# An attention loop over four engines with its per-substep order rearranged, together with loads, small products and slot counting in earlier stages

## What was changed

In `attend`: PE does the transposes first, then z, then the scores, and the product with the values last; ACT copies the turned tokens and z first, and does all eight exponentials at the end of its substep, not around z; DVE takes the maxima at the end of its substep, and moves the two norms (e3, e4) from its front to behind z's second low part. The split of the normed tokens into two parts moves from POOL (two operations ahead of four transposes) to the eviction (two transposes, then a copy on ACT and a subtraction on DVE). In `embed`, sixteen weight loads are issued by ACT at the start, three of the small products are made ahead of the token loop, and the lag of the norms goes from 7 to 5. In `attend_linear`, the second norm moves from DVE to ACT, the slots are counted with one scan, and the scatter follows 14 steps behind, not 16. The diff, cut:

```diff
@@ -236,12 +235,13 @@
-    LAG = 7
-    FIRST_LOAD = 2
+    LAG = 5
+    PAIR = 2
...
+            for dst, src in early_loads:
+                act.dma_start(dst, src).then_inc(k.fold_in, 16)
...
-    SCATTER_LAG = 16
+    SCATTER_LAG = 14
...
@@ -741,22 +773,20 @@
...
                 dve.wait_ge(sorting, n)
-                dve.tensor_copy(next_slot[:, 0, :], next_slot[:, GS, :]).then_inc(sorting, 1)
-                for i in range(GS):
-                    dve.wait_ge(sorting, n + 1 + i)
-                    dve.tensor_tensor(next_slot[:, i + 1, :], next_slot[:, i, :], counts[:, 1, i, :], ALU.add
-                                      ).then_inc(sorting, 1)
-                dve.wait_ge(sorting, n + 1 + GS)
-                dve.tensor_tensor(place, counts[:, 0, :, :], next_slot[:, 0:GS, :], ALU.add).then_inc(sorting, 1)
-                dve.wait_ge(sorting, n + 2 + GS)
+                dve.tensor_tensor_scan(k.ends.rearrange("p e s -> p (e s)"), keep_going.rearrange("p e s -> p (e s)"),
+                                       totals.rearrange("p e s -> p (e s)"), 0.0, ALU.mult, ALU.add).then_inc(sorting, 1)
...
+                if live(t, 8, SEQS):
+                    s, r = t - 8, (j - 2) % 4
+                    act.wait_ge(shift_set, s + 1)
+                    act.activation(e2[:, s, :], H[:, s, :], ACT.Identity, bias=shift[:, r:r + 1],
+                                   scale=rs[:, 1, r, :]).then_inc(written, 1)
...
@@ -1050,15 +1080,6 @@
-                q, r = seq_ahead(g, c, 1)
-                if q is not None:
-                    pool.wait_ge(ln3[4], q + 1)
-                    wait(pool, t3_in, q - 1)
-                    pool.sem_inc(k.paced)
-                    pool.tensor_copy(e3s[:, r % 2, 0, :].bitcast(F32R), e3[:, r % 2, :]).then_inc(split, 1)
-                    pool.wait_ge(split, 2 * q + 1)
-                    pool.tensor_tensor(e3s[:, r % 2, 1, :], e3[:, r % 2, :], e3s[:, r % 2, 0, :], ALU.subtract
-                                       ).then_inc(split, 1)
@@ -1075,20 +1096,21 @@
...
-                if on(n):
-                    e, zz = et[:, slot], z[half]
-                    for odd in range(2):
...
-                        pe.matmul(o, e[:, AH, cols], low, start=False, stop=True).then_inc(s_in[odd], 1)
+                q, r = seq_ahead(g, c, 2)
+                if q is not None:
+                    pe.wait_ge(ln3[4], q + 1)
+                    wait(pe, t3_out, q)
+                    wait(pe, t4_out, 2 * seqs_until(g, c - 6))
+                    for i in range(2):
+                        mm = pe.transpose(bank[6][:, S * i:S * (i + 1)], e3[:, r % 2, P * i:P * (i + 1)], k.ident)
...
                 if on(n, -HG, N - HG):
                     src = et[:, (slot + half) % 2]
@@ -1104,34 +1126,20 @@
...
-                q, r = seq_ahead(g, c, 2)
-                if q is not None:
-                    pe.wait_ge(split, 2 * q + 2)
-                    wait(pe, t3_out, q)
-                    wait(pe, t4_out, 2 * seqs_until(g, c - 6))
-                    for i in range(4):
-                        mm = pe.transpose(bank[6][:, S * i:S * (i + 1)],
-                                          e3s[:, r % 2, i // 2, P * (i % 2):P * (i % 2) + P], k.ident)
...
-                if on(n - 1):
-                    pe.wait_ge(vz_out, n)
...
+                if on(n):
+                    e, zz = et[:, slot], z[half]
...
+                        o = bank[odd][:, :].rearrange("p (a b) -> p a b", a=HP)
+                        high, low, b = (zz[:, i, odd, :, cols] for i in range(3))
+                        wait(pe, exped[odd], n)
...
+                        pe.matmul(o, e[:, AH, cols], low, start=False, stop=True).then_inc(s_in[odd], 1)
                 wait(pe, added, min(n - 2, N) if isinstance(n, int) else n - 2)
...
+                if on(n - 1):
+                    pe.wait_ge(vz_out, n)
...
@@ -1164,18 +1182,20 @@
...
-                for i in (0, 2, 1, 3, 4):
-                    if i in (0, 1):
-                        if on(n):
-                            act.wait_ge(maxed[i], n + 1)
-                            wait(act, pv_in, n - 1)
-                            for p in range(HP):
-                                a = HP * i + p
-                                ins = act.activation(probs[:, par, a, :], bank[i][:, S * p:S * (p + 1)], ACT.Exp,
-                                                     bias=neg[:, par, a:a + 1], accum_out=sums[:, par, a:a + 1])
-                            ins.then_inc(exped[i], 1)
-                    elif on(n, -HG, N - HG):
-                        i = {2: 2, 3: 0, 4: 1}[i]
+                q, r = seq_ahead(g, c, 2)
+                if q is not None:
+                    act.wait_ge(t3_in, q + 1)
+                    wait(act, s_in[1], n - j)
+                    act.copy(et[:, r // HG, AH:BH + 1, S * j:S * (j + 1)],
+                             bank[6][:, 0:2 * S].rearrange("p (a b) -> p a b", a=2)).then_inc(t3_high, 1)
+                q, r = seq_behind(g, c, 4)
...
+                for i in (2, 0, 1):
+                    if on(n, -HG, N - HG):
                         zz, two = z[1 - half], slice(2 * j, 2 * j + 2)
...
-                q, r = seq_ahead(g, c, 2)
-                if q is not None:
-                    act.wait_ge(t3_in, q + 1)
-                    wait(act, s_in[1], n - j)
-                    act.copy(et[:, r // HG, :, S * j:S * (j + 1)],
...
-                if on(n - 1):
-                    act.wait_ge(pv_in, n)
...
+                if on(n - 2):
+                    act.wait_ge(pv_in, n - 1)
+                    wait(act, back_in, n - 3)
...
+                if on(n):
+                    for i in range(2):
+                        act.wait_ge(maxed[i], n + 1)
+                        wait(act, pv_in, n - 1)
+                        for p in range(HP):
+                            a = HP * i + p
+                            ins = act.activation(probs[:, par, a, :], bank[i][:, S * p:S * (p + 1)], ACT.Exp,
+                                                 bias=neg[:, par, a:a + 1], accum_out=sums[:, par, a:a + 1])
+                        ins.then_inc(exped[i], 1)
...
@@ -1214,27 +1231,27 @@
...
-                if on(n):
+                if on(n - 1):
+                    was = c - 1
                     for odd in range(2):
-                        dve.wait_ge(s_in[odd], n + 1)
...
-                        dve.tensor_reduce(neg[:, par, HP * odd:HP * (odd + 1)],
-                                          bank[odd][:, :].rearrange("p (a b) -> p a b", a=HP),
-                                          X, ALU.max, negate=True).then_inc(maxed[odd], 1)
-                q, r = seq_ahead(g, c, 1)
+                        dve.wait_ge(exped[odd], n)
+                    dve.reciprocal(rec[:, 1 - par, :], sums[:, 1 - par, :]).then_inc(recip, 1)
+                    dve.wait_ge(recip, n)
...
+                q, r = seq_ahead(g, c, 2)
...
+                    dve.wait_ge(t3_high, q + 1)
+                    dve.tensor_tensor(et[:, r // HG, AL:BL + 1, S * j:S * (j + 1)],
+                                      bank[6][:, 0:2 * S].rearrange("p (a b) -> p a b", a=2),
+                                      et[:, r // HG, AH:BH + 1, S * j:S * (j + 1)], ALU.subtract
+                                      ).then_inc(t3_out, 1)
...
@@ -1255,24 +1272,31 @@
...
-                    if i == 2 and on(n):
-                        for odd in range(2):
-                            dve.wait_ge(exped[odd], n + 1)
-                        dve.reciprocal(rec[:, par, :], sums[:, par, :]).then_inc(recip, 1)
+                    q, r = seq_ahead(g, c, 1)
+                    if i == 0 and q is not None:
+                        dve.wait_ge(ln3[3], q + 1)
...
+                        dve.tensor_scalar(e3[:, r % 2, 0:D], H[:, q, :], mv[:, 0, r, 0:1], rs[:, 0, r, :],
+                                          ALU.subtract, ALU.mult)
...
+                    q, r = seq_behind(g, c, 3)
+                    if i == 0 and q is not None:
...
+                        dve.tensor_scalar(e4[:, r % 2, :], H[:, q, :], mv[:, 1, r, 0:1], rs[:, 1, r, :],
+                                          ALU.subtract, ALU.mult).then_inc(ln4[4], 1)
...
                     dve.sem_inc(k.paced)
                     dve.bn_stats(st[:, 0, ra, :], H[:, qa, :]).then_inc(ln3[0], 1)
                 if on(n):
...
+                    for odd in range(2):
+                        dve.wait_ge(s_in[odd], n + 1)
+                        dve.tensor_reduce(neg[:, par, HP * odd:HP * (odd + 1)],
+                                          bank[odd][:, :].rearrange("p (a b) -> p a b", a=HP),
```

More of the change, by code:

```diff
@@ L212, in embed @@
     wv, ws = k.wv, k.ws
-    first_loads = (
+    early_loads = (
+        (center[:, 0, :], A["center"][0:DA, :]), (center[0:DB, 1, :], A["center"][DA:D, :]),
+        (ws[:, 0, :], A["ws"][0:DA, :]), (ws[0:DB, 1, :], A["ws"][DA:D, :]),
```

(155 more changed lines are left out.)

112 lines of the change are left out of this document (41 added, 71 removed).

## What the kernel has to compute

```python
def _L1_attn_ref(e_s, Wqk, Wvk):
    qe = jnp.einsum('bsd,hed->bhse', e_s, Wqk)
    scores = jnp.einsum('bqd,bhkd->bhqk', e_s, qe)
    ak = jax.nn.softmax(scores, axis=2)
    ws = jnp.einsum('bhqk,bkd->bhqd', ak, e_s)
    hk = jnp.einsum('bhqd,hod->bhqo', ws, Wvk)
    Bq, Hh, Q, O = hk.shape
    return jnp.transpose(hk, (0, 2, 1, 3)).reshape(Bq, Q, Hh * O)
...
    h = _L0_tok_ref(x, L0_tok_wte, L0_tok_W_proj, L0_tok_ln_w, L0_tok_ln_b, L0_tok_W_val, L0_tok_W_out, L0_tok_trace0)
    h = h + _L0_attn_ref(_layernorm(h, axis=-1), L0_attn_W_qkv, L0_attn_b_qkv)
    h = h + _L0_ffn_ref(_layernorm(h, axis=-1), L0_ffn_Ws, L0_ffn_bs, L0_ffn_W1, L0_ffn_b1, L0_ffn_W2, L0_ffn_b2)
    h = h + _L1_attn_ref(_layernorm(h, axis=-1), L1_attn_Wqk, L1_attn_Wvk)
    h = h + _L1_ffn_ref(_layernorm(h, axis=-1), L1_ffn_w1, L1_ffn_b1, L1_ffn_w2, L1_ffn_b2, L1_ffn_router_w, L1_ffn_router_b, L1_ffn_w_down, L1_ffn_w_up)
```

## Where the time went without the edit

| what | value |
|---|---|
| time, median of 3 runs | 1104.39 us (1102.82 to 1110.21) |
| profiled execution: its own time, its span | 1113.55 us, 1111.7 us |
| busy: PE, DVE, ACT, POOL | 90%, 57%, 52%, 23% of the span |
| mean granted clock | 0.948 |
| 700 to 800 us (inside `attend`): PE, DVE, ACT, POOL busy | 100.00, 75.37, 74.51, 21.19 us |
| last scatter of the routing starts; first DMA of `experts` issued | 241.47 us; 246.89 us |
| line 1192, the copy of 128x512 turned tokens (ACT) | 0.62 us |
| line 787, a norm of 128x192 in `attend_linear` (DVE), mean | 371 ns |

### One profiled run, no edit

How to read it: one execution, slowest core, us unless ns; L and a number is a source line. 1 busy time by engine, 2 the same in 40 slices (tenths; PEclk the granted TensorE clock), 3 DMA queues, 4 the chain that set the end, 5 groups by cost and what they waited for, 6 DMA issues and landing times. The chain is left out here.

```text
span 1111.7 us, 24898 instructions
## 1 busy us (share of the span) xinstructions
PE 1004.1 (90%) x7474; PEld 901.4 (81%) x7475; DVE 637.7 (57%) x1715; ACT 580.1 (52%) x2031; POOL 258.2 (23%) x455
## 2 busy tenths in 40 slices
PE   3999998807999999499999999999999999769998
PEld 2577988706999999388888888889888888549997
DVE  3412677753211111267777777777777776566775
ACT  1322333203334443167777777777777777555662
POOL 7701244454200000245512112212222121100000
PEclk9967999958899999789999999999999999869999
DMA  5646500035111111011100000000000000000001
GB/s 137 184 146 221 172 15 25 30 101 158 34 42 39 42 39 35 25 27 39 38 1 1 0 0 0 0 0 0 0 0 0 0 1 2 1 1 26 26 28 38
DMA packets 37195, 46.55 MB, mean 42 GB/s; under 512 B 5108, under 2 KB 32974, under 8 KB 36370
## 3 DMA queue, kind: packets, MB, share of 16 engines
q1 hardware_dynamic: 26338, 32.17, 9.7%
q0 software_dynamic: 4608, 9.44, 3.0%
q10 hardware_dynamic: 6192, 4.23, 1.1%
HBM read 27.98 MB, written 14.75 MB: 38 GB/s over the span
## 5 line engine op out<-in xcount | busy, mean ns | idle before, releaser
L1174 ACT ACTIVATE wz_a<-bank,attend_free 128x128 f32<-128x128 f32 x512 | 181.0, 366 | 122.3 <-DVE attend_free L1220 120.7
L1101 PE MATMUL bank<-tokens_turned,wz_high_and_b 128*128 128x256 f32 x384 | 108.4, 282 | 0.7 <-ACT tokens_turned L1192 0.7
L1103 PE MATMUL bank<-tokens_turned,wz_low 128*128 128x256 f32 x384 | 108.9, 284 | 0.0
L1102 PE MATMUL bank<-tokens_turned,wz_high_and_b 128*128 128x256 f32 x384 | 108.4, 282 | 0.0
L1104 PE MATMUL bank<-tokens_turned,wz_high_and_b 128*128 128x256 f32 x384 | 108.1, 281 | 0.0
L1105 PE MATMUL bank<-tokens_turned,wz_high_and_b 128*128 128x256 f32 x384 | 107.5, 280 | 0.0
L1174 ACT ACTIVATION_READ_ACCUMULATOR wz_a<-bank,attend_free 128x1 f32 x512 | 104.2, 204 | 0.0
L877 PE MATMUL bank<-turned 128*128 128x128 f32 x468 | 93.2, 281 | 7.6 <-issue 5.5
L907 ACT ACTIVATE turned<-bank 128x384 f32<-128x384 f32 x78 | 37.3, 490 | 119.7 <-PE bank L878 119.7
L1254 DVE TENSOR_TENSOR z<-bank,z 64x512 fp32r<-64x512 f32 x64 | 43.8, 684 | 89.2 <-ACT z L1187 89.2
L1048 POOL TENSOR_TENSOR attend_free<-attend_free,keep 128x1 f32<-128x1 f32 x64 | 12.1, 190 | 350.4 <-DVE attend_free L1302 350.4
(11 more groups left out here) (303 smaller groups left out, 2774.8 us busy)
## 6 DMA issues: line engine op xcount, KB each, us to landing
wide<-in_w_e SPq DMA_DIRECT2D x4, 1152.0 KB
sorted_x<-wide SPq DMA_DIRECT2D x1, 3744.0 KB, 14.2
turned<-sorted_x SPq DMA_DIRECT2D x39, 96.0 KB, 1.9
sorted_y<-turned ACTq DMA_DIRECT2D x39, 96.0 KB, 1.6
wide<-in_w_e SPq DMA_DIRECT2D x4, 768.0 KB
out<-forward_free SPq DMA_DIRECT2D x32, 96.0 KB, 1.6
keep<-rows SPq DMA_DIRECT2D x8, 378.0 KB
wz_a<-in_wz SPq DMA_DIRECT2D x1, 1632.0 KB, 7.0
```

The costliest lines, as they stand in the source:

```text
L1101: pe.matmul(o, wz[:, 0, m], src[:, AH, :], start=True, stop=False)
L1102: pe.matmul(o, wz[:, 0, m], src[:, AL, :], start=False, stop=False)
L1103: pe.matmul(o, wz_low[:, m], src[:, AH, :], start=False, stop=False)
L1174: ins = act.activation(probs[:, par, a, :], bank[i][:, S * p:S * (p + 1)], ACT.Exp, bias=neg[:, par, a:a + 1], accum_out=sums[:, par, a:a ...
```

## On the chip

Run time went up by 1.2%.

| | before | after |
|---|---|---|
| time, median (13 runs each) | 1104.39 us | 1119.47 us |
| ratio to before, 95% interval | 1 | 1.0121 (1.009 to 1.0151) |
| span of the profiled execution | 1111.7 us | 1117.2 us |
| attention loop, first to last maxima | 485.84 to 961.66: 475.8 us | 467.88 to 971.13: 503.3 us |
| mean substep, 48 in the middle of the loop | 7.64 us | 8.16 us |

The kernel became 1.2% slower; 1152 us was forecast. The ratio leaves out executions in the chip's slower state, which the medians include, so it is not the quotient of the two. The loop's bounds and substeps in the last two rows are read from the starts of the maxima in the two timelines. The loop lost 27.4 us.

A forecast was written before the change was run, and what follows sets the result against it. The prediction took a serial ring over ACT and DVE as the bound: 0.9 us more in each of 64 substeps loses 58 us, 10 us are won elsewhere, so 1104 + 58 - 10 = 1152 us, 1115 to 1185 in 8 of 10 cases.

The forecast's parts named there:

- The direction and its reason: Attention loop: the new order puts nearly all ACT and DVE work in series; slower by over 1% had chance 0.80.
- the ring term: Attention loop: the chain over ACT and DVE takes 8.5 us per substep against 7.59, 58 us lost over 64 substeps.
- the eviction ahead of z's copy: Attention loop, ACT: copying turned tokens or e4 before z's copy was estimated to add 0.45 us per substep.
- The norm: Attention loop, DVE: one norm per substep was estimated at 0.5 us, between 0.91 beside POOL's work and 0.37 without.
- the two last low parts: Attention loop, DVE: the second and third low parts of z were put at 1.3 us per substep from the profile.
- the statistics: Attention loop, DVE: the statistics were estimated to add 0.15 us per substep.
- The old substep: Attention loop before the change: 7.59 us per substep, from 440 us for 348 z matmuls, six per substep.
- The front: Outside the attention loop: some 6 us from small products and some 4 us from scatters and DVE, 10 us won.
- small products: Before the attention loop: they move into PE's 17.2 us wait for the norms, with a shorter lag, winning some 6 us.
- an earlier scatter and a lighter VectorE: Two scatters fewer behind the loop and less work on DVE were to give some 4 us.
- The tempting other reading: Attention loop: PE's 25.8 us wait for ACT's output copy causes the loss; moving the copy ahead would save some 30 us.
- the ring theory: Attention loop: the ACT and DVE ring sets the substep; maxima moved early leave PE's own work, about 7.5 us.

The follow-up runs named there:

- e3: Not a run: a tensor in `attend` whose norm, two instructions on DVE, takes 0.51 us out of the ring when moved to the front.
- e4: Not a run: a tensor in `attend`, turned and copied out of PSUM by ACT; its norm on DVE takes 0.29 us.

## Review

### Why the prediction was right in direction and wrong in size

**Main cause: shown.** The change put the softmax and z's splitting into one ring over two engines that run their instructions in order. Maxima (VectorE), eight exponentials, an eviction and z's first copy (ScalarE), three low parts of z, a norm and statistics (VectorE), then the next maxima: the starts in the trace add up to 8.20 us in one substep, 8.16 on the mean, against 7.64 before. The loop of 64 substeps took 503.3 us against 475.8. With the old attention stage alone put back, the loop took 475.8 us and the kernel 0.9907 (0.9879 to 0.9936) of before, where the change as made took 1.0121 (1.009 to 1.0151). The two times lie 29.2 us apart (1119.47 and 1090.27), the two loops 27.4.

The Trainium skill says in "Trainium Architecture — The Big Picture", Inside one NeuronCore, that each engine has its own instruction stream and that engines synchronise only through semaphores. The trace agrees on the streams, and shows that each is run in its order: none of the eight exponentials needs z's copy of the next substep or the other way round, and still that copy starts only when the last exponential and the eviction behind it are through, 3.06 us after the first exponential.

**The direction and its reason held.** The prediction said that the new order runs nearly all of this in series. Two runs on the changed kernel bear it out in opposite senses. Putting one more copy between the exponentials and z's copy lengthened the substep by 0.27 us, the distance by which that copy pushed z's copy back. Taking the norms out from between the low parts shortened it by 0.41 us, 8.16 to 7.75, against 0.40 read from the trace (0.29 for the norm e4, 0.51 for e3, which is two instructions; each substep has one of them), and the kernel went to 0.9953 (0.9934 to 0.9972) of before.

**The step that failed: the size of the ring term.** The prediction set 8.5 us against 7.59 per substep and multiplied by 64: 58 us. Measured were 8.16 against 7.64, and 27.4 us over the loop. What was off:

- The ring was put 0.34 us too long, 22 us over 64 substeps. The largest single miss is the eviction ahead of z's copy: 0.30 us from start to start, where 0.45 had been estimated (0.26 in the substeps that copy turned tokens there). The norm cost 0.40 on the mean against 0.5, the two last low parts 1.21 against 1.3, the statistics some 0.13 against 0.15. Estimates that were each a little high had been added along a chain where nothing averages out.
- The old substep was 7.64 us in the middle of the loop, not 7.59: 3 us.
- 0.52 us times 64 would still be 33 us. The first and last substeps of the loop, where not every part is there, lost only 2.3 us in 15 steps (111.6 against 109.3).

A difference of two numbers near 8 was forecast. An error of 4% in the ring became one of half in the result.

**The front: forecast 10 us, measured 10.2, partly by luck.** With all of the change but the attention stage the kernel took 1090.27 us against 1100.47. The prediction gave some 6 us of this to small products that were to move into PE's first wait of 17.2 us, and some 4 us to an earlier scatter and a lighter VectorE. The two profiles show other parts. PE's first wait did not go but became one of 14.6 us for the early loads, the small products ran behind it, and the first transposes of tokens started at 26.0 us where they had started at 17.2; the first product of `fold_trace` came only 2.8 us earlier (68.7 us against 71.5). From the first product of `attend_linear` to the first of `experts`, with the scatter between, it took 153.5 us against 160.7, which is 7.2 less. One profile of each kernel, with granted clocks that differ in stretches of the front, does not fix these two terms, and no run separates them. The start of the attention loop in the two profiles alone would have given 18 us: in the profiled execution of before the granted clock was 0.50 (the 1.2 GHz level) from 70 to 80 us, after PE had been shown fully busy from 40 us on, and PE's part of the stage `fold_trace` there lasted from 71.5 to 91.5 us against 68.7 to 78.6 after.

**The tempting other reading, disproved.** In the changed kernel PE waits 25.8 us between 500 and 940 us for the copy of the attention output, about the loss. With that copy moved ahead the wait was gone, PE waited 47.4 us for the norms, and the loop took 16.3 us more. With the norms taken out of the ring and the copy left in its place, the wait fell to 9.6 us by itself. The wait shows where an engine with slack happens to stop.

**What the ring theory itself got wrong.** It took this one ring to be all that held the loop above PE's own work. With the maxima moved ahead of the last two low parts, the substep was expected at 7.5 us and stayed at 8.24. The cut ring was replaced by another through TensorE: scores, maxima, low part, norm, transposes, z, scores. With the norms moved to the front as well the substep fell to 7.46 us and the kernel to one run of 1081.36 us (before took 1106.67 in its one run on that chip), with PE shown 99.95 of 100 us busy and no wait of PE left in the trace between 500 and 900 us. At that order TensorE is the likely bound, which no run tests by itself; at the order of the change it is not the bound.

**Whether TensorE was the bound before stays partly open.** It was shown busy 100.00 of 100 us at 7.64 us per substep and 99.95 at 7.46, so that display does not tell them apart. The Trainium skill, "Perfetto Trace Analysis", Identifying the Most-Contended Engine, says that matmul busy time is no good measure of how close TensorE is to its roofline, and that its headroom is to be judged by the arithmetic done and by the share of weight loads; the trace agrees weakly, with 89.36 us of weight loads in 100 before, 80.48 in the changed kernel and 90.10 in the one with both moves. The old ring and PE's own work lay close together. Of the 0.18 us between 7.64 and 7.46, an estimate gives 0.11 to PE's own work: the old order has one transpose of 128x128 more per substep, and four of them in a row took 0.60 us before where one takes 0.27, so 0.11 for each further one. The rest is not split.

### What to carry to other kernels

When several engines run one loop in fixed orders, write the ring down before moving anything: start with the wait that ends an engine's longest idle time, follow it through every instruction that stands between on each engine, whether or not the data need it, and add start-to-start distances. An instruction costs only if it stands on the longest ring, so the same norm costs 0.41 us behind z's second low part and nothing beside the exponentials. Cut one ring and look for the next, and do not take an engine's new wait for the cause until the loop gets shorter without it.

### What the runs showed of the hardware beyond that

On ScalarE the duration shown was more than what the instruction cost in a chain: the output copy of 128x256 showed 0.43 us, the next instruction started 0.27 us after it, and the substep grew by 0.27 us. VectorE's norm of 128x192 took 0.91 us where POOL's subtraction ran beside it before (707.25 to 708.16 us, POOL from 707.32 to 708.05) and 0.37 us after, when that subtraction was gone. The Trainium skill, "GPSIMD Engine Reference", Specifications, says that GpSimd shares SBUF interfaces with VectorE and contends with some of its instructions; this trace agrees. It was not any work of POOL that did this, as the prediction's "beside POOL's work" could be read: in the loop of before the norm next to that one, with POOL idle, took 0.37 us (714.84), one beside POOL's copy 0.38 (691.87), and one that the subtraction overlapped only in its last 0.18 us 0.37 (676.66).
